# Graph network: turning sums one unit later and making logits two units ahead in the softmax round

**Profile.** How to read it: one execution, slowest core, us unless ns; L and a number is a source line. 1 busy time by engine, 2 the same in 40 slices (tenths; PEclk the granted TensorE clock), 3 DMA queues, 4 the chain that set the end, 5 groups by cost and what they waited for, 6 DMA issues and landing times. The chain is left out here.

```text
span 7808.9 us, 146215 instructions
## 1 busy us (share of the span) xinstructions
PE 6464.4 (83%) x45931; PEld 3676.4 (47%) x45931; DVE 5269.1 (67%) x9173; ACT 1671.9 (21%) x2928; POOL 5721.9 (73%) x5779
## 2 busy tenths in 40 slices
PE   2599999999589999999949999999986777777777
PEld 1355555555245555555525555555543444444444
DVE  6366666666356666666626666666667888888886
ACT  0011111111111111111111111111113454544453
POOL 3777777777677777777777777777766777777774
PEclk9999999999789999999969999999987888888886
DMA  8344444444244444444424444444432444444442
GB/s 340 79 106 115 108 108 109 109 109 109 55 101 110 106 115 107 109 110 109 105 50 107 109 110 107 115 109 109 108 86 85 128 131 127 130 126 131 126 133 86
DMA packets 1180192, 884.88 MB, mean 113 GB/s; under 512 B 802627, under 2 KB 954886, under 8 KB 1179462
## 3 DMA queue, kind: packets, MB, share of 16 engines
q1 hardware_dynamic: 731414, 318.56, 16.4%
q10 hardware_dynamic: 262720, 361.38, 12.8%
q0 software_dynamic: 185456, 195.90, 11.9%
HBM read 500.86 MB, written 374.35 MB: 112 GB/s over the span
## 5 line engine op out<-in xcount | busy, mean ns | idle before, releaser
L531 POOL DMA_INDIRECT G<-table,idx x5376 | 5302.3, 986 | 1700.5 <-issue 1646.9
L803 PE MATMUL psN<-oh,pieces 128*64 128x512 bf16 x32928 | 3796.6, 387 | 21.8 <-issue 21.8
L803 PEld LDWEIGHTS psN<-oh,pieces 128*64 128x64 bf16 x32928 | 1839.7, 112 | 1748.3 <-issue 167.8
L1070 DVE TENSOR_SCALAR oh<-away 128x1024 bf16<-128x1024 int16 x5488 | 2093.3, 439 | 178.2 <-PE psN L803 100.5
L1117 DVE TENSOR_TENSOR_SCAN sT<-keep,sT,psN 128x512 f32<-128x512 uint8 x588 | 750.2, 1276 | 559.3 <-ACT psN L626 552.8
L630 ACT ACTIVATE So<-psS 128x512 f32<-128x512 f32 x588 | 352.2, 599 | 3334.4 <-PE psS L812 3334.4
L1106 DVE TENSOR_TENSOR_SCAN afill<-keep,afill,psV 128x512 f32<-128x512 uint8 x588 | 746.8, 1270 | 470.3 <-PE psV L829 469.8
L829 PE MATMUL psV<-ident,V 128*128 128x128 f32 x2352 | 416.8, 303 | 579.8 <-DMA V<-start_rows 556.7
L838 PEld LDWEIGHTS psB<-ident,G 128*128 128x128 f32 x4032 | 569.8, 218 | 478.5 <-issue 407.9
L838 PE MATMUL psB<-ident,G 128*128 128x128 f32 x4032 | 676.9, 319 | 32.8 <-DMA G<-table,idx 32.4
L1110 DVE TENSOR_TENSOR pre<-afill,psB 128x512 f32<-128x512 f32 x504 | 346.4, 687 | 492.9 <-PE psB L838 487.9
(11 more groups left out here) (144 smaller groups left out, 3432.7 us busy)
## 6 DMA issues: line engine op xcount, KB each, us to landing
V<-start_rows SPq DMA_DIRECT2D x1176, 128.0 KB
sums<-So ACTq DMA_DIRECT2D x1176, 128.0 KB
numden<-So ACTq DMA_DIRECT2D x392, 256.0 KB
G<-table,idx POOLq DMA_INDIRECT x5376
near<-src_rows SPq DMA_DIRECT2D x112, 512.0 KB
start_rows<-So ACTq DMA_DIRECT2D x32, 1617.0 KB, 12.2
keep<-keep_d SPq DMA_DIRECT2D x226, 224.0 KB
maxima<-big ACTq DMA_DIRECT2D x196, 256.0 KB
```

The costliest lines, as they stand in the source:

```text
L531: pool.indirect_dma_start(out=G[:, g, k, h, :], out_offset=None, in_=table, in_offset=bass.IndirectOffsetOnAxis(ap=idx[:, q, c + 2 * k + h ...
L803: ins = pe.matmul(psD[D * h:D * h + D, :], pieces[:, a, s, :], oh[:, n, h * UE:(h + 1) * UE], start=(a == 0 and s == 0), stop=False, skip_ ...
L1070: ts(oh[:, oh_at(q, a), :], away[:, q, :], float(a), None, ALU.is_equal).then_inc(oh_ready, 1)
```

**Starting point.**

- time, median of 3 runs: 7810.91 us (7801.71 to 7812.89)
- the profiled execution: 7810.76 us, its span 7808.9 us
- busy in the span: PE, DVE, ACT, POOL: 83%, 67%, 21%, 73%
- 6300 to 6900 us, in the softmax round: PE, DVE, ACT, POOL busy: 439.75, 509.54, 297.33, 443.80 us of 600
- the same stretch: granted TensorE clock, DMA share: 0.86, 0.42

**Computes.**

```python
msg = jax.nn.relu(x[src]) + EPS
logits = msg * t
seg_max = jax.ops.segment_max(logits, dst, num_segments=N)
e = jnp.exp(logits - seg_max[dst])
denom = jax.ops.segment_sum(e, dst, num_segments=N)
w = e / denom[dst]
agg = jax.ops.segment_sum(msg * w, dst, num_segments=N)
out = agg + x
h = jax.nn.relu(out @ W1 + b1)
return h @ W2 + b2
```

**Modification.** TensorE turns the sums of unit j-1 behind the picks of unit j, in place of the sums of unit j behind them. ScalarE does the middle of unit j first, then logit and penalty of unit j+2, then the copies of unit j-1. The order on VectorE and GpSimd is unchanged, and so are all buffers and the work itself.

```diff
--- before.py
+++ after.py
@@ -719,13 +719,14 @@
 
             def turn(i, first=False, last=False):
                 for j in range(TURN):
-                    if not (last and j == TURN - 1):
-                        front(*after(i, j))
                     middle(i, j)
+                    if not (last and j >= TURN - 2):
+                        front(*after(*after(i, j)))
                     if not (first and j == 0):
                         back(*ahead(i, j))
 
             front(0, 0)
+            front(0, 1)
             turn(0, first=True)
             with act.Fori(1, TURNS - 1) as i:
                 turn(i)
@@ -905,19 +906,22 @@
                             ins.then_inc(b_ready, 1)
                 ins.then_inc(s_turned, 1)
 
-            def turn(i, last=False):
+            def turn(i, first=False, last=False):
                 for j in range(TURN):
                     if not dense(j + 2) and not (last and j >= TURN - 2):
                         front(*after(*after(i, j)))
                     picks(i, j)
-                    back(i, j)
+                    if not (first and j == 0):
+                        back(*ahead(i, j))
 
             pe.wait_ge(pieces_ready, LAYERS + 1)
             front(0, 0)
             front(0, 1)
-            with pe.Fori(0, TURNS - 1) as i:
+            turn(0, first=True)
+            with pe.Fori(1, TURNS - 1) as i:
                 turn(i)
             turn(TURNS - 1, last=True)
+            back(TURNS - 1, TURN - 1)
 
             pe.wait_ge(mlp_loaded, 80)
             def last_product(g):
```

**After the run.** About level: a run takes 0.42% less time than it did.

The changed kernel takes 7777.75 us (7773.72 to 7784.12, six runs), the kernel before in the same sessions 7812.13 us (7801.71 to 7818.79, six runs). The ratio is 0.9958, 95% interval 0.9945 to 0.9971: 34 us faster. The prediction was 7752 us, 59 us faster than the 7811 us it started from. The sign and, in the main, the mechanism came out; the forecast time was 26 us too low.

A forecast was written before the change was run, and what follows sets the result against it. The prediction took the compute side as the bound, GpSimd next; of 11 us of waits per turn 4.8 could be kept, 14 x 4.8 = 67 us. Taking 55 to 60 us off 7811 us, it forecast 7752 us, between 7722 and 7795.

The forecast's parts named there:

- the compute side sets the pace, and GpSimd stands 3.8% behind it as the next bound: Softmax round: compute sets the pace at 127.4 us per turn; GpSimd without waits for indices would need 122.6 us.
- only 4.8 us per turn can be kept before GpSimd sets the pace, 14 x 4.8 = 67 us: Softmax round, 14 turns: GpSimd's gathers cap the gain at 67 us, of which 55 to 60 us were taken.
- The few microseconds that the prediction expected at the end: After the last gather: perhaps a few more microseconds gained, since less compute is left there.
- most of VectorE's 11 us of waits per turn, for masks and for the dense unit's penalty, go: VectorE in the softmax round: waits of 40.9 us for masks and 29.6 us for a penalty, in 800 us, mostly go.
- the exponentials stand behind copies that wait for the later turning; 1 us of wait in two units of each lap loses 56 us: ScalarE's in-order work makes VectorE wait, 56 us lost; with late maxima about 7835 us; chance of slower 0.07.
- The further wait for maxima that are stored late: Softmax round, in the case of a slower kernel: a further microsecond lost per lap for maxima stored late.
- both waits of VectorE come from TensorE standing before the sums, and the change lets the picks run in that time and prepares logits earlier: Softmax round: TensorE's 178.0 us wait in 800 us causes VectorE's mask and penalty waits, 11 us per turn.

**Why the prediction was right in sign and mechanism, and too large.**

**The main cause.** The kernel became 34 us faster because TensorE no longer stands idle before VectorE's sums: in 800 us of the softmax round that wait fell from 178.0 to 38.9 us. The picks ran earlier, VectorE's waits for mask buffers fell from 40.9 to 14.3 us, and the compute side became faster than GpSimd's gathers, which then set the pace and kept the gain small. With eight gathers per unit the change gave 34 us (7812.13 to 7777.75 us); with six, in the kernel before and in the changed one alike, it gave 148 us (7812.12 to 7664.31 us). About 114 us of what the change frees is therefore hidden behind the gathers.

**The step "the compute side sets the pace, and GpSimd stands 3.8% behind it as the next bound": right.** Leaving out a quarter of the gathers made the kernel before only 10 us faster (ratio 0.9988). The same cut in the changed kernel gave 113 us. In the changed kernel TensorE waits 90.1 of 800 us for gathers, and GpSimd waits 0.3 us for indices where it had waited 30.1.

GpSimd issues all gathers of these kernels, and no run tried another engine. The Trainium skill (GPSIMD Engine Reference, "8. Key points") calls GpSimd the "only option" for indirect gathers. The same section of the Trainium skill says that GpSimd shares its SBUF interfaces with VectorE, with contention where a VectorE instruction runs in a 2-port perf mode or has two SBUF inputs. The trace agrees that VectorE's work can lengthen a gather. The masks beside which this shows read a single tile (`away`), so two inputs are not the reason here; whether a perf mode is, no run shows. Lines from the timeline of the changed kernel (start us, us; in brackets the idle time before):

```profile
6880.84 0.95 POOL L531 DMA_INDIRECT G<-table,idx  x1 [0.30 <-issue]
6881.06 3.41 DVE L1074 TENSOR_SCALAR oh<-away 128x1024 bf16<-128x1024 int16 x9
6882.09 1.09 POOL L531 DMA_INDIRECT G<-table,idx  x1 [0.30 <-issue]
6883.49 1.10 POOL L531 DMA_INDIRECT G<-table,idx  x1 [0.30 <-issue]
...
6886.24 0.94 POOL L531 DMA_INDIRECT G<-table,idx  x1 [0.30 <-issue]
```

The two gathers that began while VectorE made masks (L1074) took 1.09 and 1.10 us. Over the 623 gathers from 6600 to 7400 us, the 222 that overlap mask making took 1.04 us on average and 145 of them over 1.0 us. The 18 that overlap only the making of `away`, from which the masks are compared, took 1.06 us. The other 383 took 0.946 us, none over 0.96 us, beside scans as without them. An estimate from these rows: this lengthening is 23 of the 800 us, some 50 us over the 1344 gathers of the round, in a kernel that the gathers hold. No run moved the masks to try it.

**The step "only 4.8 us per turn can be kept before GpSimd sets the pace, 14 x 4.8 = 67 us", of which 55 to 60 us were taken: the step that failed.** The mechanism was right, this term was mis-sized. It took 30.1 us of index waits in 800 us as the rate of the whole round. The whole round holds 41.2 us of them, not 67. In the kernel before, the gathers began at 5904.8 us. Lines from its timeline show the first, the longest and the last wait of over half a microsecond for an index list (start us, us; in brackets the wait before):

```profile
6345.83 1.01 POOL L531 DMA_INDIRECT G<-table,idx  x1 [2.95 <-DMA idx<-src]
...
7364.40 0.94 POOL L531 DMA_INDIRECT G<-table,idx  x1 [6.67 <-DMA idx<-src]
...
7489.45 0.95 POOL L531 DMA_INDIRECT G<-table,idx  x1 [1.33 <-DMA idx<-src]
```

Between the first and the last, such a wait came once a turn: ten in 14 turns, six of them in the 800 us that were read. This fits a GpSimd that starts the round without a lead and waits only once it has run far enough ahead.

Over 1400 us a gather came every 1.317 us before and every 1.287 us after, where the prediction had 1.327 and 1.277. Both ends were off by 0.010 us, and 0.030 x 1344 gathers is 40 us. From the first gather to the last the round became 33.5 us shorter: the index waits fell by 39.4 us (41.2 to 1.8), but the gathers' own busy time rose by 3.9 us (1323.50 to 1327.37), and the rest is in the gaps between them. The few microseconds that the prediction expected at the end came: the tail behind the last gather was 6.3 us shorter.

**The step "most of VectorE's 11 us of waits per turn, for masks and for the dense unit's penalty, go": right, but a new wait came.** With six gathers per unit in both kernels the turn fell from 126.0 to 116.0 us, so 10.0 us of compute time were freed. With the gathers as they are, VectorE waits 14.3 us of 800 for mask buffers (40.9 before) and shows no wait for penalties (29.6 before). It waits 39.1 us for exponentials, a wait that the kernel before did not show in this window.

**The way to the other side, "the exponentials stand behind copies that wait for the later turning; 1 us of wait in two units of each lap loses 56 us": the wait came, the loss did not.** Over the round of the changed kernel VectorE waits 61 times for exponentials, about two units in each of the 28 laps, and 100.8 us in all, more than the 56 us of that sum. The kernel gained all the same, since the gathers set its pace; with six gathers per unit these waits are 45.9 us. The further wait for maxima that are stored late was 4.1 us over the round, not a microsecond per lap. With ScalarE's new order and TensorE's old one the kernel did lose: it took 7897.4 us, 76 us more than the kernel before beside it (7821.83 us). ScalarE there waits up to 6.7 us for the dense unit's late picks and then makes two copies before the next exponentials, and VectorE waits 85.4 us for these over the round. That run had the old turning, so the later turning was not the cause of that loss.

**The step "both waits of VectorE come from TensorE standing before the sums, and the change lets the picks run in that time and prepares logits earlier": only the picks made the measured gain.** With TensorE's new order alone the kernel took 7786.41 us, ratio 0.9958 to the 7821.83 us beside it, the same ratio as with both. VectorE's waits for masks went (40.9 to 1.3 us of 800), but those for penalties rose (29.6 to 60.8 us): the penalty did not come from TensorE's wait alone and needed ScalarE's new order. This matters only where gathers do not bind: with six gathers per unit the kernel took 7735.79 us without that order and 7664.31 us with it.

**What to carry to other kernels.**

Before counting a gain on one chain, find the next chain and add up its slack over the whole stage: a waiting engine that first has to build up a lead shows its slack late, and a window taken there overstates it. Two halves of a reordering should be tried apart and with the next bound lifted: here one half alone made all of the measured gain, and the other alone lost 76 us though it is worth 71 us behind the bound. After this change the next gain in this round is to be sought in fewer gathers, or in less time per gather, for which the masks made beside them are the first place to look, and not in the order of the compute engines.

**What the runs showed of the hardware.**

In the changed kernel GpSimd issues one gather behind the other: about 0.98 us busy and 0.30 us of gap each, 1.287 us in all over 1088 of them, with the DMA engines only 42% busy in the same stretch. The 0.98 us are two kinds of gather: 0.946 us on average for the 383 of 623 that lie beside no mask making, never over 0.96 us, and 1.04 us for the 222 beside it. The part of the program ahead of the softmax round, the same in all kernels here, ended at times that differ by up to 12 us between the profiled runs (first gather of the round at 5904.8 us in the kernel before, 5911.9 us in the changed one, 5916.4 us with ScalarE's half alone). A difference of 10 us in the whole kernel is thus better read from the stage itself.
